# Waits of DVE, ACT and POOL held by the instructions themselves in a two-layer gated cross-attention block on eight cores

## The chip, the cores and the metric

The kernel runs on one Trainium2 chip, on all 8 of its cores, each with its own share of the batch and the same program. The metric is the device time of the slowest core in microseconds (us), the median of several runs. The engines are PE (TensorE, matmuls), PEld (its weight loads), DVE (VectorE), ACT (ScalarE), POOL (GpSimd) and SP (SyncE, which here only issues DMAs). Each engine has a sequencer that reads its instructions; in the profile the sequencer's own instructions stand under DVEq, ACTq, POOLq, PEq and SPq.

## The reference

Two layers of gated cross-attention and a feed-forward part, for x of 16 x 128 x 256 and a context of 16 x 128 x 64, all fp32:

```python
x = x + tanh(g_xattn[0]) * (attn(layernorm(x), ctx, heads=16, groups=4) @ Wc.T + bc)
x = x + tanh(g_ffn[0])   * (sparsify_2to4(silu(n @ w_gate) * (n @ w_up)) @ w_down)     # n = layernorm(x), 1024 wide
x = x + tanh(g_xattn[1]) * attn(layernorm(x), ctx, heads=32, groups=8)
x = x + tanh(g_ffn[1])   * (sum_e cw[:, e] * expert_e(n) + shared_expert(n))            # 8 experts of 176, the best 2 by router
# router: s = sqrt(softplus(n @ gate_w.T)); top 2 of s + gate_b; cw = s of the chosen ones
# sparsify_2to4 keeps the two largest of every four by magnitude
```

## The kernel before

Each core has two elements of the batch (B = 2) of 128 tokens by 256 channels. Each is a stream, 0 and 1, with its own tiles, four banks of PSUM and its own set of semaphores `Q[b]`; semaphores that both share are in `S`. The work of a stream runs in this order: normalisation, attention of layer 0, projection, normalisation, gated part with 2:4 sparsity, normalisation, attention of layer 1, normalisation, router and experts, output.

Every engine has its own program. It is written as generators (`stream(b)` and a few that run once, such as `split_weights` or `values`), and `merge` puts their steps into one order by a string written out by hand for each engine (`ORDER["PE"]`, `ORDER["DVE"]`, ...). So an engine's order is fixed, and an instruction that waits holds up all that stands behind it on its engine.

All synchronisation is by semaphores. A producer carries `.then_inc(sem, 1)`; a consumer has `engine.wait_ge(sem, value)` in front of it, which is an instruction of its own for the engine's sequencer (EVENT_SEMAPHORE in the trace). Also where an engine reads what it has itself written in the instruction before, such a wait stands between the two.

Names and lines that matter here, by engine:

- DVE: `norm` (statistics L822, aggregate L825 behind wait L824, subtraction of the mean L830 behind L829, variance plus epsilon L833 behind L832, scaled queries L841 behind L837, their low parts L847 behind L846); the maxima of the scores, reduce L863 behind L859; `hidden_0` to `drop` for the 2:4 sparsity (L914 to L958; waits L922, L928, L934, L942, L950, L956); division by the softmax sum L872 and L878 (wait L875); the router `route` (L963 to L997); experts L1044, L1053, L1056, L1066 (waits L1042, L1043, L1050, L1055, L1064); `add_to_x` L896, before whose last call stands the wait L1078.
- ACT: tanh of the gates L388 (wait L387), rows of queries and maxima L417 and L428 (L416, L426), exponentials L439 (L438), copies out of PSUM L404, L443, L447, L473 (L403, L442, L446, L472), SiLU L466, L497, L505 (for L505 the waits L502 and L504), router L485, L490, L494 (L483 and L484, L489, L493). Its tables are loaded in `table` (L369).
- POOL: `root`, the power -0.5 of the variance, L337 (wait L336); low parts of the weights L328 (L326); the issue of the last weights in `loads` (memset L292, DMAs L294 and L296).
- PE: matmuls and transposes L537 to L763. Its waits are not touched.

Of the kernel before, what the change touches and what calls it, by code (L numbers as in the profile page):

```python
# [7 lines left out]
ALU = mybir.AluOpType  # L8
# [39 lines left out]
def flamingo_block(nc, x, keys_in, params, const, wc_t, w_up, w_down, w13, w2, out):  # L48
# [30 lines left out]
    with ctx:  # L79
# [177 lines left out]
        def _(pool):  # L257
            pool.memset(neg_half[:, :], -0.5).then_inc(S["c_half"], 1)

            def values():  # L260

                pool.memset(vals[0][:, :, :, :], 0.0).then_inc(S["c_vzero"], 1)
                pool.wait_ge(S["c_vzero"], 1)
                pool.memset(vals[0][:, :, :, HD[0]:HD[0] + 1], 1.0).then_inc(S["c_v0"], 1)
# [34 lines left out]
            def constants():  # L299

                pool.memset(half[:, :], 0.5).then_inc(S["c_half"], 1)
                for h in hid:
                    pool.memset(h[:, I1:NT1 * P], 0.0).then_inc(S["c_hidzero"], 1)
                pool.memset(tie[:, :, :, :], 0.0).then_inc(S["c_tie"], 1)
                pool.wait_ge(S["c_tie"], 1)
                pool.affine_select(out=tie[:, 0], in_=tie[:, 0], compare_op=ALU.is_ge, fill=1.0,
                                   base=0, pattern=[[-1, E], [1, E]], channel_multiplier=0).then_inc(S["c_tie"], 1)
# [14 lines left out]
            def split_weights():  # L322

                for part in range(2):
                    for k in range(KT):
                        pool.wait_ge(S["c_up_hi"], 2 * part + k + 1)  # L326
                        cols = slice(I0 * part, I0 * (part + 1))
                        pool.tensor_tensor(up_lo[:, k, cols], up_raw[k][:, cols], up_hi[:, k, cols].bitcast(F32),  # L328
                                           ALU.subtract).then_inc(S["c_up_lo"], 1)
                        yield  # L330
            def root(b, n):
# [4 lines left out]
                pool.wait_ge(q["veps"], n + 1)  # L336
                pool.tensor_tensor(rs[b][:, :], ve[b][:, :], neg_half[:, :], ALU.pow).then_inc(q["rstd"], 1)  # L337

            def stream(b):
# [12 lines left out]
                pool.wait_ge(S["c_half"], 2)  # L352
                pool.tensor_tensor(rt[b][:, 8, :], rt[b][:, 6, :], half[:, :], ALU.pow).then_inc(q["route_root"], 1)
# [6 lines left out]
        def _(act):  # L360
# [13 lines left out]
            def round_keys():  # L374
                act.wait_ge(S["ld_key"], 16)
                act.wait_ge(S["c_ones"], 1)
                act.activation(k_split[:, :, :], k_raw, ACT.Copy).then_inc(S["c_round"], 1)
                yield

            def round_identity():  # L380
                act.wait_ge(S["ld_const"], 16)
                act.activation(ident_r[:, :], ident, ACT.Copy).then_inc(S["c_ident"], 1)  # L382
                yield

            def gates():
                table("exp_and_others")
                act.wait_ge(S["ld_par"], 16)  # L387
                act.activation(tg[:, :], graw, ACT.Tanh).then_inc(S["c_tg"], 1)  # L388
# [3 lines left out]
            def round_weights():  # L392

                for part in range(2):
                    for k in range(KT):
                        act.wait_ge(S[f"ld_up{part}{k}"], 16)
                        cols = slice(I0 * part, I0 * (part + 1))
                        act.activation(up_hi[:, k, cols], up_raw[k][:, cols], ACT.Copy).then_inc(S["c_up_hi"], 1)  # L398
                        yield

            def hi_of_x(b, n):

                act.wait_ge(Q[b]["xt_ps"], n + 1)  # L403
                act.activation(at_hi[b][:, :, :], banks[b][0][:, 0:D].rearrange("p (k t) -> p k t", k=KT), ACT.Copy)\  # L404
                   .then_inc(Q[b]["at_hi"], 1)

            def attention(b, L):
# [4 lines left out]
                act.wait_ge(q["q_hi"], L + 1)  # L412
                act.activation(xs[b][:, :, :, 2], xs[b][:, :, :, 0].bitcast(F32), ACT.Copy).then_inc(q["q_again"], 1)

                yield
                act.wait_ge(q["q_ps"], 2 * L + 1)  # L416
                act.activation(qt[b][0:MAX_ROW, 0, :], bk[0][0:MAX_ROW, :], ACT.Copy).then_inc(q["q_rows0"], 1)  # L417
                if L == 1:

                    yield  # L420
                    act.wait_ge(q["q_ps"], 2 * L + 2)
                    act.activation(qt[b][0:MAX_ROW, 1, :], bk[3][0:MAX_ROW, :], ACT.Copy).then_inc(q["q_rows1"], 1)

                def maxima_rows(t):

                    act.wait_ge(q["max_ps"], 2 * L + t + 1)  # L426
                    turned = score_bank(b, SLOT_OF[L][TURNED, 1]) if t else bk[0]
                    act.activation(qt[b][MAX_ROW:MAX_ROW + ng, t, :], turned[0:ng, :], ACT.Copy).then_inc(q["max_row"], 1)  # L428
# [3 lines left out]
                for g in range(G):  # L432
                    if g == EXPS_FIRST[L]:
# [8 lines left out]
                act.wait_ge(q["pv"], (1, 3)[L])  # L442
                act.activation(ot[b], bk[0][:, :], ACT.Copy).then_inc(q["ot"], 1)  # L443

            def hi_of_hidden(b, n, bank, count):
                act.wait_ge(Q[b]["h_ps"], n + 1)  # L446
                act.activation(ht_hi[b][:, slots(n, count), :], bank[:, 0:P * count].rearrange("p (k t) -> p k t", t=P),  # L447
                               ACT.Copy).then_inc(Q[b]["h_hi"], 1)

            def stream(b):  # L450
# [3 lines left out]
                act.wait_ge(q["on_t"], 1)  # L454
                act.activation(at_f[b], bk[2][:, 0:D].rearrange("p (k t) -> p k t", k=KT), ACT.Copy)\
# [4 lines left out]
                for c in range(2):  # L460
# [4 lines left out]
                    act.wait_ge(q["rstd"], 2)  # L465
                    act.activation(sg[b][:, cols], bk[(1, 3)[c]][:, :], ACT.Silu, scale=rs[b][:, :]).then_inc(q["silu"], 1)  # L466
                    yield
                    act.wait_ge(q["hidden"], c + 1)
                    act.activation(habs[b][:, c, :], hid[b][:, cols], ACT.Abs).then_inc(q["abs"], 1)
                for c in range(2):  # L470
                    yield
                    act.wait_ge(q["h_ps"], c + 1)  # L472
                    act.activation(ht_f[b][:, slots(c, CHT), :], bk[1 + c][:, :].rearrange("p (k t) -> p k t", t=P),  # L473
                                   ACT.Copy).then_inc(q["h_hi"], 1)
# [9 lines left out]
                act.wait_ge(q["rstd"], 4)  # L484
                act.activation(r[:, 0, :], logits, ACT.Abs, scale=rs[b][:, :])  # L485
# [3 lines left out]
                act.wait_ge(q["route_act"], ACT_ABS)  # L489
                act.activation(r[:, 1, :], r[:, 0, :], ACT.Exp, scale=-1.0).then_inc(q["route_act"], 1)  # L490
                yield
                table("natural_log_exp_and_others")
                act.wait_ge(q["route_act"], ACT_EXP)  # L493
                act.activation(r[:, 3, :], r[:, 1, :], ACT.Ln, bias=1.0).then_inc(q["route_act"], 1)  # L494
# [16 lines left out]
                def scale_odd(n):  # L511
# [4 lines left out]
                    act.wait_ge(q["hidden1"], e + 1)  # L516
                    h = hid[b][:, EI * e:EI * (e + 1)]
                    act.activation(h, h, ACT.Copy, scale=cw[b][:, e:e + 1]).then_inc(q["scaled_odd"], 1)
# [277 lines left out]
        def _(dve):  # L796
            dve.memset(k_raw[MAX_ROW:KEY_ROWS, :, :], 1.0).then_inc(S["c_ones"], 1)

            def split_keys():
                dve.wait_ge(S["c_round"], 1)  # L800
                dve.wait_ge(S["ld_const"], 16)
                dve.scalar_tensor_tensor(out=k_split[:, :, :], in0=k_raw, scalar=lo_row[0:KEY_ROWS, :],
                                         in1=k_split[:, :, :].bitcast(F32), op0=ALU.mult, op1=ALU.subtract)\
# [8 lines left out]
            def split_gate():  # L812
                dve.wait_ge(S["c_gate_hi"], 1)
                dve.tensor_tensor(gate_lo, gate_raw, gate_hi.bitcast(F32), ALU.subtract)\
# [3 lines left out]
            def norm(b, n, src, L=None):  # L818
# [5 lines left out]
                dve.wait_ge(q["stats"], n + 1)  # L824
                dve.bn_aggr(mv[b][:, :], stat[b][:, :]).then_inc(q["mvd"], 1)  # L825
                mean, root = mv[b][:, 0:1], rs[b][:, :]
                if L is None:
                    yield
                    dve.wait_ge(q["mvd"], n + 1)  # L829
                    dve.tensor_scalar(xn[b][:, :], src[:, :], mean, None, ALU.subtract).then_inc(q["norm"], 1)  # L830
                yield
                dve.wait_ge(q["mvd"], n + 1)  # L832
                dve.tensor_scalar(ve[b][:, :], mv[b][:, 1:2], EPS, None, ALU.add).then_inc(q["veps"], 1)  # L833
# [3 lines left out]
                dve.wait_ge(q["rstd"], n + 1)  # L837
# [3 lines left out]
                dve.tensor_scalar(hi.rearrange("p j (g d) -> p j g d", d=HD[L]), i, mean, root, ALU.subtract, ALU.mult)\  # L841
# [4 lines left out]
                dve.wait_ge(q["norm"], n + 1)  # L846
                dve.tensor_tensor(lo, xq[b][:, :, :], hi.bitcast(F32), ALU.subtract).then_inc(q["q_lo"], 1)  # L847

            def attention(b, L):
                q, bk, G, d = Q[b], banks[b], GROUPS[L], HD[L]  # L850
                ng = G // 2
                if L == 0:

                    yield
                    dve.wait_ge(q["q_ps"], 2)
                    dve.tensor_copy(qt[b][0:MAX_ROW, 1, :], bk[3][0:MAX_ROW, :]).then_inc(q["q_rows1"], 1)
                for m in range(G):
                    yield
                    dve.wait_ge(q["maxmm"], maxima_before(L) + m + 1)  # L859
# [3 lines left out]
                    dve.tensor_reduce(mx[b][:, t, own * part:own * (part + 1), 0:ng], s, AX.X, ALU.max, negate=True)\  # L863
# [18 lines left out]
            def add_bias(b):  # L882

                dve.wait_ge(S["ld_par"], 16)
                dve.wait_ge(S["c_tg"], 1)
                dve.scalar_tensor_tensor(out=xr[b][:, :], in0=bias, scalar=tg[:, 0:1], in1=x0[b][:, :],
                                         op0=ALU.mult, op1=ALU.add).then_inc(Q[b]["xb"], 1)

            def lo_of_x(b, n, bank):

                dve.wait_ge(Q[b]["at_hi"], n + 2)
                dve.tensor_tensor(at_lo[b][:, :, :], bank[:, 0:D].rearrange("p (k t) -> p k t", k=KT),
                                  at_hi[b][:, :, :].bitcast(F32), ALU.subtract).then_inc(Q[b]["at_lo"], 1)
# [5 lines left out]
            def lo_of_hidden(b, n, bank, count):  # L899
                dve.wait_ge(Q[b]["h_hi"], n + 1)  # L900
                r = slots(n, count)
                dve.tensor_tensor(ht_lo[b][:, r, :], bank[:, 0:P * count].rearrange("p (k t) -> p k t", t=P),
                                  ht_hi[b][:, r, :].bitcast(F32), ALU.subtract).then_inc(Q[b]["h_lo"], 1)
# [4 lines left out]
            def hidden_0(b, c):  # L908
# [3 lines left out]
                dve.wait_ge(q["rstd"], 2)  # L912
                cols = slice(CH * c, CH * (c + 1))
                dve.scalar_tensor_tensor(out=hid[b][:, cols], in0=banks[b][(2, 0)[c]][:, :], scalar=rs[b][:, :],  # L914
                                         in1=sg[b][:, cols], op0=ALU.mult, op1=ALU.mult).then_inc(q["hidden"], 1)
# [4 lines left out]
            def order_pairs(b, c):  # L920

                dve.wait_ge(Q[b]["abs"], c + 1)  # L922
                a = by_pair(b, c)
                dve.tensor_tensor(order[b][:, c, 0:4:3, :], a[:, :, 0, :], a[:, :, 1, :], ALU.is_lt).then_inc(Q[b]["first"], 1)

            def complement(b, c):

                dve.wait_ge(Q[b]["first"], c + 1)  # L928
                dve.tensor_scalar(order[b][:, c, 1:3, :], order[b][:, c, 0:4:3, :], -1.0, 1.0, ALU.mult, ALU.add)\
                   .then_inc(Q[b]["second"], 1)  # L930

            def cross_pairs(b, c):

                dve.wait_ge(Q[b]["abs"], c + 1)  # L934
# [3 lines left out]
                                  a[:, 1].unsqueeze(1).broadcast_to(shape), ALU.is_ge).then_inc(Q[b]["cross"], 1)  # L938
# [220 lines left out]
```

## Time and profile before

| | us |
|---|---|
| median of 2 runs (115.06 and 115.68) | 115.37 |
| the profiled execution | 113.29 |
| span of its slowest core, first to last instruction | 111.7 |
| spans of the eight cores | 109.8 to 111.7 |
| PE busy in that span | 83.7 (75%) |
| DVE busy | 67.0 (60%) |
| ACT busy | 61.0 (55%) |
| POOL busy | 30.7 (28%) |

The times of an execution are those of its slowest core; the profiled one lies 1.6 us above its own span, and the median of the runs lies 2.1 us above the profiled execution. A busy share says how long an engine executed, not whether it set the end.

### The profile page before, as it was taken

The page shows a single profiled execution, that of the slowest core. Times are in us where ns is not written, and L with a number is a line of the kernel's source. Part 1 is how long each engine was busy: PE and PEld are TensorE (multiplying, and loading weights), DVE is VectorE, ACT ScalarE, POOL GpSimd, SP SyncE. Part 2 cuts the span into 40 slices and gives each one's busy share as a digit, 9 for nine tenths or more (in the row PEclk, how much of TensorE's full clock was granted, in tenths as well). Part 3 has the DMA queues.
Part 4 walks back from the last instruction along what each step waited for, and adds up shares of the span by engine and source line. Part 5 has one row for each costly group of instructions (what it writes and reads, how often), then busy time and mean ns, then how long its engine had stood idle before and what let it go on. Part 6 is the DMA issues. An engine that isn't in the chain of part 4 may idle for free.

```text
span 111.7 us, 1892 instructions; the slowest of 8 cores (109.8 to 111.7 us)
## 1 busy us (share of the span) xinstructions
PE 83.7 (75%) x454; PEld 61.3 (55%) x454; DVE 67.0 (60%) x189; ACT 61.0 (55%) x118; POOL 30.7 (28%) x48
## 2 busy tenths in 40 slices
PE   0006738988699889994778699997767893999990
PEld 0006616646178578863555264642526692988990
DVE  1368726561534998896477912967108656787651
ACT  2133348968464444602433882865877388687520
POOL 2020198998292200002790200000100345000000
PEclk9999999999999999999999955899999999999999
DMA  2989996000000997000099000000000000000002
GB/s 35 217 168 180 258 387 235 6 3 0 3 6 14 408 427 313 0 0 0 3 331 248 11 0 0 0 0 0 6 0 0 0 3 3 0 0 6 0 0 94
DMA packets 4778, 9.39 MB, mean 84 GB/s; under 512 B 272, under 2 KB 3904, under 8 KB 4512
## 3 DMA queue, kind: packets, MB, share of 16 engines
q0 software_dynamic: 1888, 4.87, 14.7%
q1 hardware_dynamic: 2624, 4.14, 14.3%
q10 hardware_dynamic: 256, 0.27, 0.8%
q8 instruction: 4, 0.07, 0.3%
q14 instruction: 6, 0.05, 0.2%
HBM read 6.58 MB, written 0.26 MB: 61 GB/s over the span
## 4 chain that ended last, share of the span: by engine, by line
PE 56%; issue 13%; DVE 11%; ACT 10%; DMA 5%; SPq 1%; POOL 1%; DVEq 0%; ACTq 0%; POOLq 0%
PE bank L537 8%; PE bank L549 8%; PE bank L622 7%; PE bank L611 6%; PE bank L633 6%; PE bank L557 6%; DMA par<-in_params 5%; DVE mx L863 4%; PE bank L577 4%; PE bank L539 3%; PE bank L544 3%; PE bank L598 2%; ACT L369 1%; ACT pt L439 1%; PE bank L756 1%
## 5 line engine op out<-in xcount | busy, mean ns | idle before, releaser
L863 DVE TENSOR_REDUCE mx<-bank 128x4 fp32r<-128x512 f32 x24 | 15.5, 684 | 10.1 <-PE bank L611 10.0
L337 POOL TENSOR_TENSOR rs<-ve,neg_half 128x1 f32<-128x1 f32 x8 | 4.5, 558 | 51.8 <-DVE ve L833 51.8
L439 ACT ACTIVATE pt<-bank 128x512 f32<-128x512 f32 x24 | 13.3, 599 | 4.6 <-PE bank L622 4.4
L622 PE MATMUL bank<-qt,k 100*128 100x512 f32 (+1 forms) x24 | 10.8, 508 | 2.7 <-ACT qt L428 2.0
L611 PE MATMUL bank<-k,qt 96*128 96x256 f32 (+1 forms) x32 | 11.6, 449 | 1.6 <-ACT qt L417 0.9
L577 PE MATMUL bank<-ident_r,ht_lo 128*96 128x128 f32 x32 | 5.4, 336 | 9.2 <-ACT ident_r L382 9.0
L328 POOL TENSOR_TENSOR up_lo<-staged,up_hi 128x1024 fp32r<-128x1024 f32 x4 | 9.4, 2362 | 5.9 <-ACT up_hi L398 5.9
L577 PEld LDWEIGHTS bank<-ident_r,ht_lo 128*96 128x96 f32 x32 | 4.8, 247 | 10.2 <-issue 10.2
L611 PEld LDWEIGHTS bank<-k,qt 96*128 96x128 f32 x32 | 6.8, 255 | 6.3 <-issue 5.9
L557 PE MATMUL bank<-cst,hid 128*128 128x128 f32 x42 | 6.7, 277 | 4.2 <-DVE hid L1044 2.2
L633 PE MATMUL bank<-pt,v 128*32 128x512 f32 x48 | 7.9, 733 | 1.6 <-ACT pt L439 1.6
L369 ACT ACT_TABLE_LOAD x6 | 7.7, 1283 | 2.1 <-PEq L1091 2.0
L622 PEld LDWEIGHTS bank<-qt,k 100*128 100x128 f32 (+1 forms) x24 | 5.1, 223 | 6.4 <-issue 5.7
L537 PE MATMUL bank<-w_r,at_hi 128*128 128x352 f32 x32 | 8.2, 338 | 0.1
L557 PEld LDWEIGHTS bank<-cst,hid 128*128 128x128 f32 x42 | 4.6, 140 | 6.2 <-issue 5.8
L549 PE MATMUL bank<-w_r,at_lo 128*128 128x352 f32 x32 | 7.8, 324 | 0.0
L537 PE MATMUL bank<-up_hi,at_hi 128*128 128x512 f32 x16 | 6.8, 426 | 0.8 <-ACT at_hi L404 0.8
L544 PE MATMUL bank<-down_f,pt 128*128 128x256 f32 x32 | 7.4, 379 | 0.0
L318 POOL TENSOR_SCALAR k<-k_split,cst 100x256 fp32r<-100x256 f32 x8 | 7.3, 926 | 0.0
L505 ACT ACTIVATE pt<-bank,rs 128x176 f32<-128x176 f32 x16 | 6.3, 409 | 1.7 <-PE bank L549 1.6
L428 ACT ACTIVATE qt<-bank 2x512 fp32r<-2x512 f32 (+1 forms) x8 | 4.6, 584 | 4.0 <-PE bank L598 3.9
L539 PE MATMUL bank<-up_lo,at_hi 128*128 128x512 f32 x16 | 6.3, 394 | 0.0
(115 smaller groups left out, 172.9 us busy)
## 6 DMA issues: line engine op xcount, KB each, us to landing
w_r<-in_w POOLq DMA_DIRECT2D x1, 3168.0 KB, 11.5
staged<-in_w_up SPq DMA_DIRECT2D x4, 512.0 KB, 12.3
w_r<-in_w POOLq DMA_DIRECT2D x1, 1536.0 KB, 7.0
down_f<-in_w_down SPq DMA_DIRECT2D x2, 512.0 KB, 11.6
x<-in_x SPq DMA_DIRECT2D x2, 128.0 KB, 3.2
wc_f<-in_wc_t SPq DMA_DIRECT2D x1, 256.0 KB, 6.8
out<-x SPq DMA_DIRECT2D x2, 128.0 KB, 1.7
par<-in_params SPq DMA_DIRECT2D x1, 206.0 KB, 5.3
```

Of the source, the lines that this page charges most:

```text
L328: pool.tensor_tensor(up_lo[:, k, cols], up_raw[k][:, cols], up_hi[:, k, cols].bitcast(F32), ALU.subtract).then_inc(S["c_up_lo"], 1)
L439: act.activation(pt[b][:, g, :], score_bank(b, SLOT_OF[L][SCORES, g])[:, :], ACT.Exp, scale=float(HD[L]) ** -0.5).then_inc(q["exp"], 1)
L537: pe.matmul(o, a, w_hi[k], start=first and k == 0, stop=False)
L539: pe.matmul(o, a, w_lo[k], start=False, stop=False)
L544: done = pe.matmul(o, a[k], w[k], start=first and k == 0, stop=last and k == len(a) - 1)
L549: done = pe.matmul(o, a, w_hi[k], start=False, stop=last and k == len(a_lo) - 1)
L557: done = pe.transpose(o[:, P * k:P * (k + 1)], src(k), ident)
L577: last = pe.matmul(bk[3 * t][0:MAX_ROW, P * j:P * (j + 1)], part, ident_r[:, :], start=j == 0, stop=j == HPG - 1, skip_group_check=True)
L611: last = pe.matmul(score_bank(b, slot)[:, ng * T * i:ng * T * (i + 1)], qt[b][0:MAX_ROW, t, P * j:P * (j + 1)], k[0:MAX_ROW, ng * t:ng * ( ...
L622: pe.matmul(score_bank(b, slot)[:, :], k[rows, g, cols], qt[b][rows, g // ng, :], start=True, stop=True).then_inc(q["score"], 1)
L633: last = pe.matmul(bk[0][HALF * i:HALF * (i + 1), :], vals[L][:, b, g, :], pt[b][:, g, :], start=four == 0, stop=g >= G - 4, skip_group_ch ...
L863: dve.tensor_reduce(mx[b][:, t, own * part:own * (part + 1), 0:ng], s, AX.X, ALU.max, negate=True)\
```

## The change

On DVE, ACT and POOL, a wait that stands directly in front of one instruction is taken out as an instruction and attached to that instruction by `._wait_ge(sem, value)`. 57 lines are edited so. An instruction can hold one wait: where two waits stand in front of it, the second is attached and the first stays. Waits in front of a loop, of a call of a helper, of a DMA issue or inside a condition stay as they are (for example L875, L1050, L1078, L502 and L504), and so do all waits of PE and SP. The order of the instructions, their operands, the semaphores and their values are the same. The core of the diff:

```diff
             def root(b, n):
...
-                pool.wait_ge(q["veps"], n + 1)
-                pool.tensor_tensor(rs[b][:, :], ve[b][:, :], neg_half[:, :], ALU.pow).then_inc(q["rstd"], 1)
+                pool.tensor_tensor(rs[b][:, :], ve[b][:, :], neg_half[:, :], ALU.pow)._wait_ge(q["veps"], n + 1).then_inc(q["rstd"], 1)
...
-                    act.wait_ge(q["score"], scores_before(L) + g + 1)
                     act.activation(pt[b][:, g, :], score_bank(b, SLOT_OF[L][SCORES, g])[:, :], ACT.Exp,
-                                   scale=float(HD[L]) ** -0.5).then_inc(q["exp"], 1)
+                                   scale=float(HD[L]) ** -0.5)._wait_ge(q["score"], scores_before(L) + g + 1).then_inc(q["exp"], 1)
...
                 act.wait_ge(q["routed"], 1)
-                act.wait_ge(q["rstd"], 4)
-                act.activation(r[:, 0, :], logits, ACT.Abs, scale=rs[b][:, :])
+                act.activation(r[:, 0, :], logits, ACT.Abs, scale=rs[b][:, :])._wait_ge(q["rstd"], 4)
...
-                dve.wait_ge(q["stats"], n + 1)
-                dve.bn_aggr(mv[b][:, :], stat[b][:, :]).then_inc(q["mvd"], 1)
+                dve.bn_aggr(mv[b][:, :], stat[b][:, :])._wait_ge(q["stats"], n + 1).then_inc(q["mvd"], 1)
...
                 for m in range(G):
                     yield
-                    dve.wait_ge(q["maxmm"], maxima_before(L) + m + 1)
...
-                    dve.tensor_reduce(mx[b][:, t, own * part:own * (part + 1), 0:ng], s, AX.X, ALU.max, negate=True)\
+                    dve.tensor_reduce(mx[b][:, t, own * part:own * (part + 1), 0:ng], s, AX.X, ALU.max, negate=True)._wait_ge(q["maxmm"], maxima_before(L) + m + 1)\
                        .then_inc(q["max"], 1)
...
-                dve.wait_ge(Q[b]["keep"], c + 1)
                 h = hid[b][:, CH * c:CH * (c + 1)]
-                dve.tensor_tensor(h, h, keep[b][:, c, :], ALU.mult).then_inc(Q[b]["drop"], 1)
+                dve.tensor_tensor(h, h, keep[b][:, c, :], ALU.mult)._wait_ge(Q[b]["keep"], c + 1).then_inc(Q[b]["drop"], 1)
```

## Rows read from the trace of the kernel before

**Rows 1.** The page's head, its busy line, and the ended-last chain by engine:

```profile
span 111.7 us, 1892 instructions; the slowest of 8 cores (109.8 to 111.7 us)
...
PE 83.7 (75%) x454; PEld 61.3 (55%) x454; DVE 67.0 (60%) x189; ACT 61.0 (55%) x118; POOL 30.7 (28%) x48
...
PE 56%; issue 13%; DVE 11%; ACT 10%; DMA 5%; SPq 1%; POOL 1%; DVEq 0%; ACTq 0%; POOLq 0%
```

**Rows 2.** Waits: who waited for whom, total us, times, longest:

```profile
DVE mx L863 <- PE bank L611: 10.0, 7, 4.5
...
ACT pt L439 <- PE bank L622: 4.4, 5, 2.3
```

**Rows 3.** The chain in order of time (start, us, what), into DVE:

```profile
11.57 0.03 issue
11.59 0.02 DVEq L859
11.62 0.05 issue
11.66 0.38 DVE mx L863
```

**Rows 4.** The chain, into ACT:

```profile
9.86 0.02 issue
9.88 0.02 ACTq L416
9.90 0.04 issue
```

**Rows 5.** Two waits by line: count, ns shortest/median/longest, first and last start:

```profile
L859 DVEq EVENT_SEMAPHORE  x24: 21/21/21, 11.6 to 74.3; - x24
...
L438 ACTq EVENT_SEMAPHORE  x24: 17/17/17, 18.0 to 79.6; - x24
```

**Rows 6.** Timeline of DVE (start, us, instruction), dense stretch after 48 us:

```profile
48.30 0.69 DVE L937 TENSOR_TENSOR pt<-pt 128x512 bf16<-128x512 f32 x1
48.90 0.68 DVE L958 TENSOR_TENSOR hid<-hid,keep 128x512 f32<-128x512 f32 x1
...
51.76 0.17 DVE L825 BATCH_NORM_AGGREGATE mv<-stat 128x2 f32<-128x6 f32 x1
52.04 0.15 DVE L833 TENSOR_SCALAR ve<-mv 128x1 f32<-128x1 f32 x1
```

**Rows 7.** The chain: first and last edited waits on it:

```profile
7.29 0.02 ACTq L387
...
102.17 0.02 DVEq L1055
```

**Rows 8.** The chain: two waits in a row on DVE:

```profile
93.78 0.02 DVEq L1042
93.81 0.05 issue
93.85 0.02 DVEq L1043
93.87 0.06 issue
```

**Rows 9.** The chain, behind POOL's wait L336:

```profile
52.25 0.09 issue
```

**Rows 10.** Clock by slice of 2.8 us; busy us of PE, PEld, DVE, ACT, POOL:

```profile
PEclk9999999999999999999999955899999999999999
...
50.00:53.00 3.00, 1.37 (x11) 1.11 (x10) 2.09 (x9) 0.60 (x1) 0.66 (x2) 1.00 0.00 0
```

**Rows 11.** The chain: one matmul at either level of the clock:

```profile
70.28 0.42 PE bank L622
...
71.39 0.24 PE bank L622
```

**Rows 12.** Core 7: span and mean granted clock:

```profile
core 7: 111.6 us, clock 0.985
```

More of the change, by code:

```diff
@@ L262, in values @@
                 pool.memset(vals[0][:, :, :, :], 0.0).then_inc(S["c_vzero"], 1)
-                pool.wait_ge(S["c_vzero"], 1)
-                pool.memset(vals[0][:, :, :, HD[0]:HD[0] + 1], 1.0).then_inc(S["c_v0"], 1)
+                pool.memset(vals[0][:, :, :, HD[0]:HD[0] + 1], 1.0)._wait_ge(S["c_vzero"], 1).then_inc(S["c_v0"], 1)
                 yield
@@ L351, in stream @@
                 pool.wait_ge(q["route_dve"], DVE_SOFT)
-                pool.wait_ge(S["c_half"], 2)
-                pool.tensor_tensor(rt[b][:, 8, :], rt[b][:, 6, :], half[:, :], ALU.pow).then_inc(q["route_root"], 1)
+                pool.tensor_tensor(rt[b][:, 8, :], rt[b][:, 6, :], half[:, :], ALU.pow)._wait_ge(S["c_half"], 2).then_inc(q["route_root"], 1)
                 yield
@@ L386, in gates @@
                 table("exp_and_others")
-                act.wait_ge(S["ld_par"], 16)
-                act.activation(tg[:, :], graw, ACT.Tanh).then_inc(S["c_tg"], 1)
+                act.activation(tg[:, :], graw, ACT.Tanh)._wait_ge(S["ld_par"], 16).then_inc(S["c_tg"], 1)
                 act.activation(gate_hi, gate_raw, ACT.Copy).then_inc(S["c_gate_hi"], 1)
@@ L453, in stream @@
                 yield
-                act.wait_ge(q["on_t"], 1)
-                act.activation(at_f[b], bk[2][:, 0:D].rearrange("p (k t) -> p k t", k=KT), ACT.Copy)\
+                act.activation(at_f[b], bk[2][:, 0:D].rearrange("p (k t) -> p k t", k=KT), ACT.Copy)._wait_ge(q["on_t"], 1)\
                    .then_inc(q["at_hi"], 1)
@@ L828, in norm @@
                     yield
-                    dve.wait_ge(q["mvd"], n + 1)
-                    dve.tensor_scalar(xn[b][:, :], src[:, :], mean, None, ALU.subtract).then_inc(q["norm"], 1)
+                    dve.tensor_scalar(xn[b][:, :], src[:, :], mean, None, ALU.subtract)._wait_ge(q["mvd"], n + 1).then_inc(q["norm"], 1)
                 yield
-                dve.wait_ge(q["mvd"], n + 1)
-                dve.tensor_scalar(ve[b][:, :], mv[b][:, 1:2], EPS, None, ALU.add).then_inc(q["veps"], 1)
+                dve.tensor_scalar(ve[b][:, :], mv[b][:, 1:2], EPS, None, ALU.add)._wait_ge(q["mvd"], n + 1).then_inc(q["veps"], 1)
                 if L is None:
@@ L836, in norm @@
                 yield
-                dve.wait_ge(q["rstd"], n + 1)
                 i = src[:, :].rearrange("p (g j d) -> p j g d", j=HPG, d=HD[L])
                 hi, lo = (xs[b][:, :, :, k] for k in range(2))
-                dve.tensor_scalar(hi.rearrange("p j (g d) -> p j g d", d=HD[L]), i, mean, root, ALU.subtract, ALU.mult)\
+                dve.tensor_scalar(hi.rearrange("p j (g d) -> p j g d", d=HD[L]), i, mean, root, ALU.subtract, ALU.mult)._wait_ge(q["rstd"], n + 1)\
                    .then_inc(q["q_hi"], 1)
@@ L920, in order_pairs @@
             def order_pairs(b, c):
-                dve.wait_ge(Q[b]["abs"], c + 1)
                 a = by_pair(b, c)
-                dve.tensor_tensor(order[b][:, c, 0:4:3, :], a[:, :, 0, :], a[:, :, 1, :], ALU.is_lt).then_inc(Q[b]["first"], 1)
+                dve.tensor_tensor(order[b][:, c, 0:4:3, :], a[:, :, 0, :], a[:, :, 1, :], ALU.is_lt)._wait_ge(Q[b]["abs"], c + 1).then_inc(Q[b]["first"], 1)
             def complement(b, c):
-                dve.wait_ge(Q[b]["first"], c + 1)
-                dve.tensor_scalar(order[b][:, c, 1:3, :], order[b][:, c, 0:4:3, :], -1.0, 1.0, ALU.mult, ALU.add)\
+                dve.tensor_scalar(order[b][:, c, 1:3, :], order[b][:, c, 0:4:3, :], -1.0, 1.0, ALU.mult, ALU.add)._wait_ge(Q[b]["first"], c + 1)\
                    .then_inc(Q[b]["second"], 1)
             def cross_pairs(b, c):
-                dve.wait_ge(Q[b]["abs"], c + 1)
                 a = by_pair(b, c)
@@ L979, in route @@
[L979 to L980 removed]
+                dve.tensor_tensor(r[:, 9, :], r[:, 8, :], gb, ALU.add)._wait_ge(q["route_root"], 1).then_inc(q["route_dve"], 1)
+                dve.tensor_scalar(r[:, 10, :], r[:, 8, :], rs[b][:, :], None, ALU.mult)._wait_ge(q["rstd"], 4).then_inc(q["route_dve"], 1)
                 yield
                 dve.wait_ge(q["route_dve"], DVE_BIAS)
[L983 removed]
@@ L984, in route @@
                 own = rt[b][:, 9, :].unsqueeze(2).broadcast_to([P, E, E])
                 other = rt[b][:, 9, :].unsqueeze(1).broadcast_to([P, E, E])
-                dve.tensor_tensor(cmp[b][:, 0], other, own, ALU.is_ge)
+                dve.tensor_tensor(cmp[b][:, 0], other, own, ALU.is_ge)._wait_ge(S["c_tie"], 3)
                 dve.tensor_tensor(cmp[b][:, 1], other, own, ALU.is_gt).then_inc(q["route_dve"], 1)
                 yield
-                dve.wait_ge(q["route_dve"], DVE_CMP)
-                dve.tensor_tensor(cmp[b][:, :, :, :], cmp[b][:, :, :, :], tie[:, :, :, :], ALU.mult).then_inc(q["route_dve"], 1)
+                dve.tensor_tensor(cmp[b][:, :, :, :], cmp[b][:, :, :, :], tie[:, :, :, :], ALU.mult)._wait_ge(q["route_dve"], DVE_CMP).then_inc(q["route_dve"], 1)
```

118 lines of the change are left out of this document (38 added, 80 removed).

## The prediction

> **What bounds the kernel now.** I read the page's head and busy line first: the span is 111.7 us, no engine fills it (PE 75%, the others 28 to 60%), and of the chain that ended last PE has 56% while "issue", time in which an engine waits for nothing that the profile shows, has 13% [rows 1]. So the kernel is neither PE-bound nor DMA-bound: two streams of one batch element each hand work round PE, DVE and ACT, and the end is set by PE's dense stretches joined by hand-overs. The list of waits says the same: DVE sat idle 10.0 us in front of the maxima for PE, ACT 4.4 us in front of the exponentials for PE [rows 2]. Those totals are slack, not price; what a hand-over costs has to be read from the chain in order of time.
>
> There each hand-over to DVE shows as four pieces. PE's matmul ends; 0.03 us later the sequencer's own instruction DVEq L859 (the separate wait) starts and takes 0.02; 0.05 later the reduce runs [rows 3]. On ACT it is 0.02, 0.02, 0.04 [rows 4]. The reader should see that a waiting engine instruction starts some 0.09 us after its releaser, of which about 0.03 pass before the wait is met and 0.06 to 0.07 after it. The change touches only the second part, since the releaser and its signal are the same.
>
> **What is removed.** 241 separate waits in one execution: 134 on DVE, 91 on ACT, 16 on POOL (summed over the 57 edited lines; one line carries 24 of them, at 21 ns on DVE, and another 24 at 17 ns on ACT [rows 5]). Their records add up to 134 x 0.021 + 91 x 0.017 + 16 x 0.017 = 4.6 us, but most lie beside other work and count for nothing. In the dense DVE stretch the wait of L958 had long been met while L937 ran: L937 starts at 48.30, takes 0.69, and L958 starts at 48.90, that is 0.09 before L937 has ended [rows 6]. A met wait costs nothing there today, because the sequencer works ahead of the busy engine. PE is that cover wherever it is dense. If the cover were gone, each would cost its 0.07.
>
> **What lies on the path.** I went down the chain from the first such wait, ACTq L387 at 7.29, to the last, DVEq L1055 at 102.17 [rows 7], and kept those that (a) are edited and (b) are followed at once, within 0.1 us, by the instruction whose wait they are, not by the end of an earlier instruction of the same engine. That leaves 26. Of these 22 stand alone: on ACT 10 (L387, L403, L416 twice, L438, L442, L472, L489, L493 twice), on DVE 11 (L859 four times, L832 twice, and L922, L824, L829, L837, L846), on POOL one (L336). The other 4 are the second wait of a pair (L484 twice, L1043, L1055), whose first stays separate. Not counted, because they are unchanged: L875, L1050, L502, L504 and L1078, and every hand-over into PE.
>
> **The price of one.** For the second of a pair the rows settle it. After the first wait (DVEq L1042) come 0.05, the second wait 0.02, 0.06, then the instruction [rows 8]: with the second wait held, one sequencer instruction of 0.02 with one step of about 0.045 to 0.05 in front of it goes, 0.065. Four of them: 4 x 0.065 = 0.26 us, which I take as sure, as long as both were met together.
>
> For a wait alone no row of this trace shows a held wait, so it is bounded. At the top everything behind the met wait goes: 0.02 + 0.045 = 0.065. At the bottom the held instruction needs the same time to leave once its semaphore stands: 0. Below nothing: the slowest start behind a met wait in the chain is POOL's, 0.09 [rows 9]; a held instruction that needed that after its signal would be 0.09 - 0.065 = 0.025 worse than now. I take 0.05. The reason is in the rows: from the end of one wait to the start of the next sequencer instruction pass 0.05 us [rows 8], as much as from the end of a wait to the start of the engine's instruction (0.04 and 0.05 [rows 3, 4]). So what follows a met wait is nearly all the sequencer's fetching of the next instruction, and that is just what would now be done beforehand; 0.015 is left for the engine taking it.
>
> The Trainium skill (Perfetto Trace Analysis, "Per-engine timelines") has a DVE or ACT instruction pushed into a wait queue, with decode before its semaphore wait. By this picture nearly all of the 0.065 goes, and 22 x 0.065 + 0.26 would give 1.7 us.
>
> **The sum.** 22 x 0.05 + 0.26 = 1.36 us. In its own bounds: 0.26 + 22 x 0 = 0.26 at the least, 0.26 + 22 x 0.065 = 1.69 at the most. What is late next where a stall goes: PE, whose matmuls wait for the same products through its own separate waits; those stay. The profiled execution took 113.29 us (span 111.7 and 1.6 around it); it would become 111.9. The median of the runs shown is 115.37, 2.1 above it; I move it by the same amount: 115.37 - 1.36 = 114.0.
>
> No wait is added, so nothing new queues in front of anything. Two things do move. A held wait lets the sequencer run on to what stands behind it: on POOL that is the memset and issue of the last weights (L292 to L296), which still stand behind `root` in the engine's order. They can't overtake it, and their data is read much later. SP's queue isn't touched; ACT's two issues are the first things it does.
>
> **Rivals.** *A, nothing is gained on a waiting engine (change 0 to 0.4 us: 115.1).* The held instruction leaves its queue no sooner after the signal than the sequencer now sends it; only the four pairs gain, 0.26. For it: nothing here shows the held form, and the satisfied waits are free already [rows 6]. Against it: the equal 0.05 of rows 8. The Trainium skill (VectorE: DVE Perf Modes, "The DRAIN you can't avoid") says to minimize the number of operations, not the semaphores, since these cost nothing extra in a chain of copies. By it the sum would be 0; the trace agrees where the engine is busy, and disagrees where it waits (0.09 us between a releaser and its follower).
>
> *B, the clock comes along (112.3).* The granted clock falls from 2.4 to 1.2 GHz for two slices of the page and part of a third, from about 64 us on; ahead of it lies the stretch in which PE works least, 1.37 of the 3 us from 50 to 53, while DVE is busy for 2.09 [rows 10]; the same scoring matmul takes 0.42 at the low level and 0.24 at the full one [rows 11]. A mean clock of 0.985 is 0.015 x 2 x 111.6 = 3.3 us at the low level on core 7 [rows 12]. If shorter gaps kept PE from falling on all cores, core 7 would win at most half of its 3.3, 1.7 us: 115.37 - 1.36 - 1.7 = 112.3. Against it: the gaps in front of the fall are DVE's own work, which becomes shorter by a few tenths only. The same mechanism could add such a stretch and eat the gain; that widens the range upward.
>
> *C, the other side: a held wait ends the overlap of neighbours (116.0).* Today DVE starts an instruction 0.07 to 0.09 before its predecessor has ended, even across a met separate wait; across an unmet one on its own predecessor the start comes 0.11 after the end (L825 ends at 51.93, L833 starts at 52.04) [rows 6]. If a held wait, met or not, were looked at only once the engine has drained, each such neighbour would start not 0.08 before its predecessor's end but some 0.07 behind it (the 0.11 less the sequencer's part), 0.15 later. Eight edited instructions between 47.9 and 51.8 stand so on the chain (L937 and L958 of the rows are two, L825 is the last), and I put five more elsewhere (repeated maxima, neighbours in the last expert stage), an estimate: 13 x 0.15 = 2.0 us lost, against 1.36 won: 115.37 + 0.6 = 116.0. It decides from 9 such neighbours on (9 x 0.15 = 1.36). Against it: no reason in the trace why the engine should drain for a signal that already stands.
>
> That the change does not do what it says can't be excluded before its trace is seen, but its lines would still be there as DVEq and ACTq records; its time is A's.
>
> **How the numbers follow.** Chances: the forecast (gain 0.7 to 1.7) 0.58, A 0.16, B 0.14, C 0.12. The forecast's own range is 113.7 to 114.7; A ends at 115.4, C's middle is 116.0, B's is 112.3. Two such medians differ by some tenths anyway (115.06 and 115.68 are both runs of before). Leaving out the outer part of B and of C gives 112.5 to 115.8. A measurement of this kernel can tell about 2% from no change, 2.3 us, so faster means below 113.1: B and a thin tail of the forecast, 0.17. Slower means above 117.7: C at over twice its price, or an added stretch at the low clock on top, 0.04. The rest is 0.79.
>
> **What would show it.** In the trace of after: no DVEq L859 or ACTq L416 records; from a matmul's end to the reduce's start 0.04 to 0.05 us in place of 0.09 (A: still 0.09); dense DVE neighbours still overlapping by 0.08 (C: a gap between them); about 22 fewer sequencer pieces in the chain and its "issue" share lower by a percent; hand-overs into PE unchanged. The clock's low stretches of each core tell B. The prediction is wrong if the start of the kernel (its loads) shifts by more than the sum, or if the second-longest chain has far fewer hand-overs than this one.

## The result, and the profile after

| | before | changed |
|---|---|---|
| median, us | 115.23 (10 runs) | 111.99 (11 runs) |
| ratio, 95% interval | 1 | 0.971 (0.965 to 0.977) |
| forecast | | 114.0, range 112.5 to 115.8 |

The kernel became 2.9% faster, 3.2 us between the medians where 1.36 had been summed up. The time lies below the range. (Ratios here leave disturbed executions out, medians do not, so a ratio is not quite the quotient of two medians, and held_chain, five of whose six executions were disturbed, has none.)

The page of the changed kernel: its head, busy line, granted clock by slice, and the chain by engine, as in [rows 1] and [rows 10]. Line numbers are those of the changed file.

```profile
span 111.1 us, 1651 instructions; the slowest of 8 cores (106.5 to 111.1 us)
...
PE 84.7 (76%) x454; PEld 62.1 (56%) x454; DVE 66.9 (60%) x189; ACT 61.0 (55%) x118; POOL 30.7 (28%) x48
...
PEclk9999999999999999999999855579999999999999
...
PE 61%; DVE 12%; ACT 11%; issue 7%; DMA 5%; SPq 1%; DVEq 0%; ACTq 0%
```

241 instructions are gone, exactly the removed waits; the busy times of DVE, ACT and POOL are the same. "Issue" on the chain fell from 13% to 7%, where a percent had been forecast. That is more time than the kernel won, so it is no measure of the gain: in before, the chain also steps through separate waits that were met early and calls "issue" what the engine still spent on its earlier instruction. Behind ACTq L426 at 15.78, for example, stand 0.68 us of "issue" during which ACT was still executing L398 (until 16.45). This profiled execution took 112.68 us and its slowest core, 4, had a low granted clock; the other cores matter more than it does:

```profile
core 0: 106.5 us, clock 1.000
...
core 2: 107.5 us, clock 1.000
core 3: 108.8 us, clock 0.984
core 4: 111.1 us, clock 0.953
```

Three cores of this execution (0, 2 and 7) have a mean granted clock of 1.000, which no core of before had.

The chain of the changed kernel in order of time, into DVE, where [rows 3] stand for before (L829 is L863 of before):

```profile
10.95 0.24 issue
11.19 0.78 PE bank L586 x2
11.97 0.02 issue
11.99 1.30 DVE mx L829 x2
13.29 0.14 issue
```

From the end of PE's matmul to the start of the reduce pass 0.02 us in place of 0.09 to 0.10: everything behind the met wait is gone, and some of the 0.03 in front of it. On ACT 0.02 us stand in place of the 0.08 of [rows 4] (L405 is L417 of before):

```profile
53.94 0.02 issue
53.96 0.60 ACT qt L405
```

Hand-overs into PE still take 0.14 or 0.24. The pair of waits, where [rows 8] stand for before (L988 is the wait that stayed, the second is held by L989):

```profile
93.39 0.03 issue
93.42 0.02 DVEq L988
93.44 0.06 issue
93.50 0.41 DVE hid L989
```

From the end of ACT's instruction to the start of DVE's are 0.11 us. Before it was 0.17: ahead of the four pieces of [rows 8] stands one more.

```profile
93.76 0.03 issue
```

The timeline of DVE in its dense stretch, where [rows 6] stand for before (L896 is L937 of before, L914 is L958, L797 is L825, L803 is L833):

```profile
47.38 0.68 DVE L896 TENSOR_TENSOR pt<-pt 128x512 bf16<-128x512 f32 x1
47.98 0.68 DVE L914 TENSOR_TENSOR hid<-hid,keep 128x512 f32<-128x512 f32 x1
...
50.84 0.17 DVE L797 BATCH_NORM_AGGREGATE mv<-stat 128x2 f32<-128x6 f32 x1
51.05 0.15 DVE L803 TENSOR_SCALAR ve<-mv 128x1 f32<-128x1 f32 x1
```

L914 still starts 0.08 before L896 has ended (48.06), so a held wait does not end the overlap of neighbours. L803, which waits for the instruction in front of it on the same engine, starts 0.04 after its end (51.01), before 0.11.

### The profile page after: what moved, and what is told of

The parts are those of the page before. It is cut to its first block, busy times and chain, and to the rows that moved or that the text cites. A ratio compares the mean times of both kernels' runs of the same rounds, so it can differ in the third digit from the quotient of the medians.

```text
span 111.1 us, 1651 instructions; the slowest of 8 cores (106.5 to 111.1 us)
## 1 busy us (share of the span) xinstructions
PE 84.7 (76%) x454; PEld 62.1 (56%) x454; DVE 66.9 (60%) x189; ACT 61.0 (55%) x118; POOL 30.7 (28%) x48
## 4 chain that ended last, share of the span: by engine, by line
PE 61%; DVE 12%; ACT 11%; issue 7%; DMA 5%; SPq 1%; DVEq 0%; ACTq 0%
PE bank L512 9%; PE bank L524 8%; PE bank L608 7%; PE bank L532 7%; PE bank L586 7%; PE bank L597 6%; DMA par<-in_params 5%; PE bank L519 5%; DVE mx L829 4%; PE bank L552 4%; PE bank L514 3%; ACT pt L424 3%; PE bank L573 2%; ACT L364 1%; PE bank L731 1%
## 5 line engine op out<-in xcount | busy, mean ns | idle before, releaser
L829 DVE TENSOR_REDUCE mx<-bank 128x4 fp32r<-128x512 f32 x24 | 15.7, 685 | 11.2 <-PE bank L586 11.2
L586 PE MATMUL bank<-k,qt 96*128 96x256 f32 (+1 forms) x32 | 12.4, 477 | 1.5 <-ACT qt L405 0.8
L532 PE MATMUL bank<-cst,hid 128*128 128x128 f32 x42 | 6.7, 277 | 3.9 <-DVE hid L989 2.1
L532 PEld LDWEIGHTS bank<-cst,hid 128*128 128x128 f32 x42 | 4.6, 140 | 5.7 <-issue 5.1
```

Of the source, the lines that this page charges most:

```text
L532: done = pe.transpose(o[:, P * k:P * (k + 1)], src(k), ident)
L586: last = pe.matmul(score_bank(b, slot)[:, ng * T * i:ng * T * (i + 1)], qt[b][0:MAX_ROW, t, P * j:P * (j + 1)], k[0:MAX_ROW, ng * t:ng * ( ...
```

## The experiments

Each kernel is the kernel before or the changed one with the named edit, timed beside the kernel before on the same chip. Two measures are given. The ratio is that of the time, which is set by the slowest of eight cores. The second, "equal clock", takes the clock out: of all executions' core spans, those whose mean granted clock was between 0.977 and 0.990 are averaged, and the same average of before on the same chip is subtracted. For the changed kernel this is 108.35 us (46 core spans) against 110.87 of before on the five chips of the experiments (447): -2.5 us. The five chips' own averages of before lie between 110.7 and 111.2, and spans at the same mean clock still scatter by 0.5 to 0.8 us, so this measure is good to a few tenths, and to less where few spans stand in the last column.

| kernel | median | ratio (95%) | equal clock, us | core spans |
|---|---|---|---|---|
| changed | 111.99 | 0.971 (0.965 to 0.977) | -2.5 | 46 |
| held_dve | 112.59 | 0.982 (0.974 to 0.989) | -1.5 | 21 |
| held_act | 113.34 | 0.988 (0.978 to 0.998) | -1.2 | 34 |
| held_pool | 114.96 | 0.993 (0.986 to 1.000) | -0.2 | 39 |
| both_forms | 114.77 | 0.999 (0.992 to 1.006) | -0.2 | 53 |
| held_chain | 112.18 | none given | -2.6 | 22 |
| held_rest | 114.65 | 1.000 (0.997 to 1.004) | +0.3 | 39 |
| doubled | 118.37 | 1.034 (1.028 to 1.041) | (+3.2 at 0.960 to 0.977) | 38 |
| held_attention | 114.66 | 1.004 (0.999 to 1.008) | +0.4 | 36 |
| held_norm | 115.03 | 1.006 (0.999 to 1.013) | -0.3 | 35 |
| held_handovers | 114.95 | 1.001 (0.993 to 1.009) | -0.1 | 40 |
| held_both_groups | 114.99 | 1.007 (1.001 to 1.013) | -0.6 | 31 |
| held_att_norm | 113.11 | 0.986 (0.979 to 0.993) | -1.2 | 58 |
| held_att_hand | 113.52 | 0.994 (0.989 to 0.999) | -0.9 | 41 |
| doubled_attention | 117.03 | 1.023 (1.012 to 1.034) | +1.4 | 8 |
| filled_before | 114.55 | 1.000 (0.995 to 1.004) | +0.3 | 38 |
| filled_after | 111.48 | 0.969 (0.961 to 0.977) | -2.5 | 34 |
| held_pe_too | 109.96 | 0.959 (0.953 to 0.965) | -5.7 | 11 |
| filled_pe_too | 109.04 | 0.954 (0.947 to 0.961) | -4.8 | 11 |

### By engine, and both forms at once

```diff
-                dve.wait_ge(q["stats"], n + 1)
-                dve.bn_aggr(mv[b][:, :], stat[b][:, :]).then_inc(q["mvd"], 1)
+                dve.bn_aggr(mv[b][:, :], stat[b][:, :])._wait_ge(q["stats"], n + 1).then_inc(q["mvd"], 1)
```

held_dve makes this kind of edit on DVE's lines alone, held_act on ACT's, held_pool on POOL's. both_forms adds the held wait and keeps the separate one in front.

> Only the 32 edited lines of DVE hold their waits, ACT and POOL keep separate ones. Theory 1 (what stands behind a met wait, 0.065 us, goes at each hand-over whose wait is met last, whatever the clock does): 14 of the 26 counted are DVE's, 14 x 0.065 = 0.9 us, and if the whole gain of 3.3 us is shared out in this proportion 1.8 us; so 113.4 to 114.3, and in the chain 0.02 us from a matmul's end to L863. Theory 2 (the price is about 0.05 and the excess over 1.4 us comes from the granted clock): 0.7 us, 114.5, unless cores show a mean clock of 1.0.

> Only ACT holds its waits. Theory 1: 11 of the 26 hand-overs, 0.7 us by the count, 1.4 us by its share of the whole gain, so 113.8 to 114.5. Theory 2: 0.55 us, 114.7. If ACT and DVE alone together give clearly less than the full change (3.3 us), the excess is not a sum of hand-overs but something that only the whole brings, such as the clock.

> Only POOL holds its waits (5 lines, 16 in one execution). One, at most three of them lie on a chain (L336, a root per layer): 0.07 to 0.3 us, not to be told from before; ratio 0.997 to 1.0.

> The changed kernel with each of the 57 removed waits put back in front of the instruction that also holds it. If the gain is the removal of the sequencer's instruction, this is the kernel before again: 115.2 within 0.5 us, and 0.09 us from a matmul's end to the reduce. If holding itself changes how the engine queues (neighbours, order), some of the gain stays, 113.6 or less.

DVE alone brings 1.5 us at equal clock, ACT alone 1.2, together 2.7 against 2.5 of the full change: the gain is shared out by engine as theory 1 has it, and far above theory 2's 0.7 and 0.55. POOL's is within the noise. both_forms is the kernel before again; its chain shows the four pieces of [rows 3] unchanged, though the reduce holds its wait as well:

```profile
56.21 0.03 issue
56.24 0.02 DVEq L859
56.26 0.04 issue
56.30 0.70 DVE mx L863
```

So it is the sequencer's own instruction that costs; holding brings nothing while it is there, and costs nothing either. Rival C is refuted by this too.

The stretch in which no core of before or of the changed kernel loses clock shows the sum most cleanly. From the start of PE's 261st matmul record to that of its last (73.1 to 108.0 us before), mean of the eight cores of each profiled execution, worked out from the starts in the traces:

```
before 34.90   both_forms 34.90   held_dve 34.47   held_act 34.48   changed 34.07   held_pe_too 33.38   doubled 36.64
```

DVE -0.43, ACT -0.42, both -0.83 us.

### Which lines, and what one more wait costs

held_chain holds only the 19 lines that the prediction had counted on the chain, held_rest only the other 38. doubled is the kernel before with each of the 57 waits written twice:

```diff
+                    dve.wait_ge(q["maxmm"], maxima_before(L) + m + 1)
                     dve.wait_ge(q["maxmm"], maxima_before(L) + m + 1)
```

> Only the 19 lines of the prediction's count (L336, L387, L403, L416, L438, L442, L472, L484, L489, L493, L824, L829, L832, L837, L846, L859, L922, L1043, L1055) hold their waits. If the count named the right hand-overs and only their price and repetitions were off, nearly the whole gain of the full change is here: ratio to before 0.970 to 0.978. If hand-overs outside the count matter as much, 0.985.

> The other 38 lines hold their waits, the 19 counted ones are separate. By the prediction's count the chain has none of these as its last wait: 0 to 0.3 us, ratio 0.997 to 1.0. If waits that are met early cost time too, or the chain view hid a good part of the hand-overs, 1 to 1.5 us: ratio 0.987 to 0.991.

> The kernel before with each of the 57 edited waits written twice. One more sequencer instruction of the size seen between the two waits of a pair, 0.065 us, at each hand-over on the path. With 26 of them 1.7 us more: 117.0, ratio 1.015. If as many hand-overs count as the full change's gain stands for (3.3 / 0.065 = 50), 118.5, ratio 1.028.

The 19 lines bring all of it (-2.6 us at equal clock), the 38 others nothing, although each group removes about the same number of instructions (121 and 120). A wait that was met early is free; the count named the right lines. One more wait at each place costs 3.4%, 3.9 us. In the chain of that kernel it is one more pair of pieces, here on ACT (L404 and L405 are the two copies):

```profile
11.50 0.02 issue
11.52 0.02 ACTq L404
11.54 0.04 issue
11.58 0.02 ACTq L405
11.59 0.04 issue
```

That is 0.06 us on ACT (0.07 on DVE), so 3.2 us at equal clock stand for some 50 hand-overs, where removing one stands for 36 (2.5 / 0.07). Lengthening may pull stretches onto the path in which PE was the bound, which shortening can't do; no trace was read for this.

### Groups of the counted lines

held_attention holds L416, L438 and L859, held_norm holds L336, L824, L829, L832, L837 and L846, held_handovers the ten others; held_both_groups, held_att_norm and held_att_hand are the three pairs of these groups. doubled_attention writes attention's three twice.

> Only L416, L438 and L859, the hand-overs of attention, are held (52 in one execution); my count has 7 of them on the chain, 0.45 us at an equal clock. At equal clock the full change gains 2.4 us, some 11 hand-overs more than counted. If those are in attention, whose maxima and exponentials follow each other, this kernel gains 1.0 to 1.2 us at equal clock; if they are in the norms and the router, 0.5.

> Only the waits inside the norms are held: L824, L829, L832, L837, L846 on DVE and L336 on POOL (36 in one execution, four norms in each of two streams). The count has 7 of them on the chain, 0.45 us. If every hand-over of a norm counts, five to six in a row and four norms one after the other on a stream's own chain, 20 or more are on the path: 1.3 us and more, ratio 0.985.

> Only the other counted lines are held: L387, L403, L442, L472, L484, L489, L493, L922, L1043, L1055 (32 in one execution). The count has 12 of them, 0.8 us, ratio 0.993. If the norms bring only their 0.45 us, this one has to bring the rest, 1.5 us or more, ratio 0.985.

> The two groups together, that is the 19 counted lines without attention's three. If the gains add up and attention's lines bring nothing, this is the full gain (ratio 0.971 to 0.978, 2.4 us at equal clock). If it takes attention's too for a chain to become shorter, it is less, 0.983.

> The kernel before with L416, L438 and L859 written twice. If attention's hand-overs are off the path because PE is the bound there, nothing changes: ratio 1.0. If they are on a chain that is as long as another one, holding them gains nothing but lengthening them costs: 7 x 0.065 = 0.45 us or more, ratio 1.004 to 1.01.

> Attention's three lines and the norms' six are held, the ten others separate. If one stream's chain goes through attention while the other's goes through its norms, this pair shortens both and gains 1.5 us and more at an equal clock. If all three groups are needed, 0.5 us or less.

> Attention's three lines and the ten others (L387, L403, L442, L472, L484, L489, L493, L922, L1043, L1055) are held, the norms' separate. By the same argument 1.0 to 1.5 us at an equal clock if these hand-overs are the other stream's chain; 0.5 us or less if the norms belong to it.

None of the expectations with a sum in them holds. Attention alone +0.4, norms -0.3, the others -0.1 us at equal clock; by the count they should bring 0.45, 0.45 and 0.8. The pairs bring 0.6, 1.2 and 0.9, all three 2.6. Over the whole span the gains do not add up.

The traces show where they fail to. One execution of each kernel is cut here at the starts of PE's 1st, 81st, 261st and last matmul record (us, worked out from the traces). The first part is the mean of the eight cores; the middle part the mean of those cores that were at the low clock for 3.4 us in it (2 to 6 of the eight); the last part the median of the eight, which lie within 0.07 us of each other but for three cores (one of held_norm, two of held_attention, 1.5 longer). held_att_hand is missing, as its traced execution was the one described at the end.

| kernel | first | middle | last |
|---|---|---|---|
| before | 20.3 | 43.8 | 34.90 |
| held_attention | 20.6 | 43.9 | 34.78 |
| held_norm | 20.9 | 43.4 | 34.75 |
| held_handovers | 20.4 | 43.5 | 34.58 |
| held_both_groups | 21.1 | 43.2 | 34.47 |
| held_att_norm | 19.8 | 43.2 | 34.64 |
| held_chain | 19.5 | 43.0 | 34.06 |
| changed | 19.7 | 42.6 | 34.07 |
| held_rest | 20.1 | 43.8 | 35.06 |

In the last part, the cleanest, the groups bring 0.12, 0.15 and 0.32 us alone. That is 0.59 together, what nine counted hand-overs at 0.065 make. Both pairs shown are the sums of their groups to within 0.04 (0.43 and 0.26). Only all three together bring more, 0.84, that is 0.25 above the sum. In the middle part the sums hold to within 0.2. What does not add up over the whole span therefore lies mainly in the first part, whose mean goes from 0.7 above before to 0.8 below; there the cores of one execution differ by up to 3 us, and the arrival of the weights plays into it.

Lengthening attention's hand-overs costs 2.3% of the time, but part of that is clock: only 8 of 48 spans reached the level of the equal-clock measure (+1.4), the 28 at the next lower one (0.960 to 0.977) are 0.3 longer than before's, and the last part is 0.19 longer. Two chains of about the same length, one in each stream and tied by the fixed orders of the engines, would explain both the 0.25 and a cost without a gain: shortening one leaves the other, lengthening either is felt. That is an inference; no second chain was followed, and it was not shown which hand-overs form it.

### The clock

filled_before and filled_after put nine matmul calls (18 in the trace) into the idle stretch of PE ahead of stream 1's last transposes:

```diff
+                    if b == 1 and c == 1:
+                        pe.wait_ge(q["hidden"], 1)
+                        for _ in range(9):
+                            pe.matmul(bk[2][:, 0:P], ident, ident, start=True, stop=True)
                     pe.wait_ge(q["drop"], c + 1)
```

> The kernel before, with nine matmuls of 128 x 128 that compute nothing used, put where PE waits for DVE's last `drop` of stream 1 (about 1.5 us idle at 50.4 to 51.9 us). It asks whether the low level of the clock, which every core-run of before shows (none of 320 above 0.985), follows from that idle stretch. If so, cores reach a mean clock of 1.0 and the kernel gains 1 us and more: ratio 0.985 to 0.992. If not, the clock stays at 0.94 to 0.985 and the time is that of before, or 0.3 us more where the filler runs over.

> The same nine matmuls in the changed kernel. If the clock follows from this stretch, most cores come to 1.0 and 107.5 us of span (a quarter of the core-runs of the changed kernel are there now), so the slowest core is near 108.5 and the time near 110.2. If not, 112.0 and the clock spread as in the changed kernel.

PE in filled_after, core 3: the filler is L713 and closes the gap between L532 and the next L532, to the point of overrunning it.

```profile
49.53 0.63 PE L532 MATMUL bank<-cst,hid 128*128 128x128 f32 x4
49.99 2.17 PE L713 MATMUL bank<-cst 128*128 128x128 f32 x18
52.00 0.60 PE L532 MATMUL bank<-cst,hid 128*128 128x128 f32 x4
```

Neither time moved, and the clock did not either: no core span of filled_before reached 1.0 (of 112), 8 of 56 in filled_after against 25 of 104 in the changed kernel. That the low level follows from this one idle stretch is refuted; other idle stretches of PE were not filled.

The clock itself did change with the edit, though. Of 920 core spans of before (115 executions) none had a mean of 1.0; of 104 of the changed kernel 25 had, with 107.6 us. (47 spans of before were near 0.941, with 114.8 us, and none of the changed kernel's; but held_rest, no faster than before, has none among 104 either, so that says nothing of the edit.) In the executions that the ratios use, the slowest of the eight cores takes on average 112.8 us before (49) and 109.9 after (7), 2.9 less, where the mean at equal clock is 2.4 less in the same executions. So about 0.5 us of the slowest core's gain came with the clock. held_dve has 14 of 48 at 1.0, held_act 3 of 48, held_att_norm 16 of 104, held_norm 6 of 96, and held_rest none of 104: by and large it goes with the gain in the hand-overs, though held_att_hand gained 0.9 with none of 88 (its one strange execution aside). By what mechanism was not shown.

### PE as well

held_pe_too is the changed kernel with the last of PE's waits held by the first matmul behind it, through helpers in PE's program:

```diff
+            def holding(ins):
+                if held:
+                    ins._wait_ge(*held.pop())
+                return ins
+            def pe_matmul(*a, **k):
+                return holding(pe.matmul(*a, **k))
```

> The changed kernel, and PE's matmuls hold the last of the waits in front of them as well. In the trace after, a hand-over into PE takes 0.14 us and at the larger moving sizes 0.24. Theory 1 carried over: PE too loses 0.06 at each of its some 30 hand-overs on the chain, 1.8 us, so 110.2. Rival: PE's weight load has to stand behind the wait as well and its latency is the array's own, so nothing changes, 112.0; or it gets slower because the weight loads are no longer started ahead, 112.5 or more.

> The same filler in the kernel in which PE holds its waits too (109.96). If the filler keeps the clock, 108.5; else 110.0 or a little more.

It is the fastest direction found: 0.959 of before, and 2.0 us below the changed kernel by the medians. Level by level of the clock its spans are 2.4 to 3.2 us shorter (104.8 against 107.6 at 1.0, 105.2 against 108.4 at 0.985, 107.4 against 109.8 at 0.969), each from few spans; in the last 34 us it is 0.69. Its chain (L520 are PE's matmuls, recorded by the helper's line):

```profile
15.07 0.03 issue
15.10 0.59 ACT qt L414
15.69 0.04 issue
15.73 7.93 PE bank L520 x32
```

From ACT's end to PE's start 0.04 us, before 0.14 and more: 0.10 per hand-over, more than on the other engines. The rival that PE's weight loads would suffer and eat the gain is refuted by the time. With the filler it took 109.04 us, 0.954; the two intervals overlap widely and its equal-clock value is not better (few spans), so I call the filler without shown effect. Both beat the changed kernel.

## Why the prediction was wrong

**Bounds and view: right.** The hand-overs on the chain were the place; 19 of 57 lines bring everything, the others nothing (held_chain, held_rest).

**The price: the step that failed first.** "I take 0.05" for each of the 22 single hand-overs was too low, and so was its upper end of 0.065. Measured: 0.07 on DVE (0.09 to 0.02), 0.06 on ACT (0.08 to 0.02), 0.07 between neighbours on DVE (0.11 to 0.04); the pair 0.06, as forecast. The bound was wrong because I took the 0.03 in front of the met wait [rows 3] as the signal's way alone; a held wait needs 0.02 from the releaser's end to its own start in all. At 0.07 the sum would have been 1.8 us. The Trainium skill (Perfetto Trace Analysis, "Per-engine timelines") has decode ahead of the semaphore wait for an instruction in the wait queue. The trace agrees: nothing of the 0.04 to 0.05 behind the wait was left.

**The count: failed second.** 26 came from one core's chain, and by its own two conditions it should have had L1064 as a 27th, where the instruction follows 0.08 behind the wait. So counted, the chains of the eight cores of that execution have 27 to 31. With 0.07 these give 1.9 to 2.2 us. Measured at equal clock are 2.5, so the sum along one chain stays short even with the right price, by 0.3 us or somewhat more. In the last part of the span (the groups above) 0.25 of it appears only when all three groups are held; why is open, and so is the rest.

**The rivals.** A (nothing gained on a waiting engine) is refuted by the 0.02; where engines are busy, satisfied waits are free as [rows 6] had it, and held_rest has it too. The Trainium skill (VectorE: DVE Perf Modes, "The DRAIN you can't avoid") has semaphores cost nothing extra in a chain of copies. The runs agree for a busy engine and disagree for a waiting one, by 0.06 to 0.07 us per hand-over. C is refuted by the overlap of 0.08 that stayed. B was set apart as another case with 0.14 and priced at 1.7 us. What happened is the forecast's mechanism and a part of B's gain together, about 0.5 us of the slowest core, by a way that stays open. Treating them as exclusive was a fault of its own: the hand-overs alone, 115.37 - 2.5 = 112.9, would have stayed just inside the range, and the clock's part carried the time out of it.

**The median of before.** It moved by 0.14 us with more runs, which explains next to nothing of the 2.0 between forecast and measurement.

## What to carry to other kernels

Where engines hand small pieces round, attach the wait to the instruction on every engine, PE too: 0.06 to 0.07 us per hand-over on ACT and DVE, 0.10 on PE, and nothing was lost in the time where the wait was met early. (Held alone, those 38 lines made the last part 0.16 us longer on every core, for a reason not shown; beside the other 19 they cost nothing, 34.07 against 34.06.) Price such an edit by what lies between the releaser's end and the waiting instruction's start, count on all cores' chains, and test groups of edits both alone and together, stretch by stretch: the sum held where the stretch was quiet, and was hidden by the scatter of the first 20 us over the whole span. With eight cores the time is that of the slowest, so compare spans at an equal clock before giving a mechanism the whole difference.

## What the runs showed of the hardware

- A separate wait costs the sequencer 0.04 to 0.05 us behind its own 0.02 even when it is met at once: two in a row cost 0.06 (ACT) and 0.07 (DVE).
- The mean granted clock of a core takes steps (1.0, 0.985, 0.969, 0.954, 0.941), and each lower step has a longer span: 107.6, 108.4, 109.8 and 110.4 us for the upper four in the changed kernel.
- The profiled execution of held_att_hand took 257 us, with 192 to 194 us on six cores and 255 to 256 on two. It is left out of the ratio and of the equal-clock average above. On its slowest core the matmuls of L535 were almost three times as long (L544 of before, 379 ns there), while DVE's reduces kept their length:

```profile
span 255.8 us, 1807 instructions; the slowest of 8 cores (192.3 to 255.8 us)
...
L535 PE MATMUL bank<-down_f,pt 128*128 128x256 f32 x32 | 27.2, 1102 | 0.0
L853 DVE TENSOR_REDUCE mx<-bank 128x4 fp32r<-128x512 f32 x24 | 16.6, 691 | 35.9 <-PE bank L602 35.2
```

The granted clock of every core was 1.0 in that record, so what held PE back does not show in that column. It happened once in 12 runs of that kernel and in no other kernel.
